# A graph attention kernel whose GpSimd waits for the first eight row gathers of a step before it issues the other eight

## What was changed

GpSimd waits, ahead of the ninth gather of each step, until the semaphore of the slot shows that the first eight of this step have landed (16 counts for each gather).

```diff
                     pool.wait_ge(slot_read, k - SLOTS + 1)
                 for j in range(SC):
                     c = k * SC + j
+                    if j == SC // 2:
+                        pool.wait_ge(landed[s], 16 * (k // SLOTS * SC + j))
                     pool.indirect_dma_start(msg[:, s, j, :], None, mem.h_table[:, :],
                                             bass.IndirectOffsetOnAxis(ap=mem.src_idx[:, c:c + 1].bitcast(u32), axis=0))\
                         .then_inc(landed[s], 16)
```

## The program it belongs to

```python
h = jnp.einsum('nf,fhd->nhd', x, W)
a_src = jnp.sum(h * att_src, axis=-1)
a_dst = jnp.sum(h * att_dst, axis=-1)
e = jax.nn.leaky_relu(a_src[src] + a_dst[dst], NEG_SLOPE)
e_max = jax.ops.segment_max(e, dst, num_segments=N)
e_exp = jnp.exp(e - e_max[dst])
denom = jax.ops.segment_sum(e_exp, dst, num_segments=N)
alpha = e_exp / (denom[dst] + 1e-16)
msg = h[src] * alpha[:, :, None]
out = jax.ops.segment_sum(msg, dst, num_segments=N)
```

## Where the time went without the edit

| | |
|---|---|
| time, median of 3 runs | 3996.14 us (3994.21 to 3997.22) |
| profiled execution: its own time, its span | 3998.92 us, 3997.2 us |
| attention's first gather, last gather start | 134.5 us, 1293.9 us |
| first start of the next stage's work on `room` | 1369.9 us |
| gathers of `h_table` rows | 784, DVE's first scores at 158.88 us |
| of them begun by 600 us | 335 |
| last gather of step 0: start, duration | 154.98 us, 0.95 us |
| last gather of step 21 | the 352nd, starts at 623.47 us |
| granted TensorE clock from 500 to 1000 us | 0.87 |
| DMA busy share from 500 to 1000 us | 0.51 |
| busy from 500 to 1000 us | PE 425, DVE 343, GpSimd 393 us |

### One profiled run, no edit

The page is one execution under the profiler, slowest core; times in us unless marked ns, Lnnn a source line. Parts: engine busy times, 40 slices in busy tenths (PEclk is TensorE's granted clock), DMA queues, the critical chain, the costliest instruction groups (busy, mean ns, idle before and its releaser), DMA issues. The chain is left out here.

```text
span 3997.2 us, 54347 instructions
## 1 busy us (share of the span) xinstructions
PE 3103.4 (78%) x13452; PEld 2305.2 (58%) x13453; DVE 1823.6 (46%) x3470; ACT 822.8 (21%) x1397; POOL 2070.2 (52%) x2020
## 2 busy tenths in 40 slices
PE   5378788888888674999904889999999874649991
PEld 4255565666666463666604777888888633425550
DVE  4466676666666652111156444444444425311114
ACT  5100000000000131322201332233232232113330
POOL 0677777777666054222204777777777400543330
PEclk8678888888888855999957999999999996669996
DMA  4455555544434124222235555555555201232225
GB/s 146 131 159 146 155 143 153 144 142 138 119 120 116 67 73 173 84 82 72 79 134 175 156 156 153 152 155 150 155 150 146 67 0 49 76 121 85 84 85 203
DMA packets 313072, 489.04 MB, mean 122 GB/s; under 512 B 54845, under 2 KB 212862, under 8 KB 312702
## 3 DMA queue, kind: packets, MB, share of 16 engines
q0 software_dynamic: 95232, 263.59, 22.4%
q1 hardware_dynamic: 199308, 194.22, 15.7%
q10 hardware_dynamic: 18388, 29.78, 2.2%
HBM read 404.96 MB, written 82.42 MB: 122 GB/s over the span
## 5 line engine op out<-in xcount | busy, mean ns | idle before, releaser
L808 POOL DMA_INDIRECT room<-h_table,src_idx x784 | 866.9, 1106 | 301.0 <-issue 235.5
L1850 POOL DMA_INDIRECT em_msg<-xn_table,src_idx x784 | 774.2, 988 | 368.7 <-issue 238.5
L1031 PE MATMUL at_ps<-room,at_member 128*128 128x264 f32 x2336 | 668.6, 439 | 34.9 <-DVE at_member L822 17.7
L1031 PEld LDWEIGHTS at_ps<-room,at_member 128*128 128x128 f32 x2336 | 476.4, 213 | 169.2 <-DVE room L915 47.1
L1931 PE MATMUL em_psa<-em_msg,em_member 128*128 128x256 f32 x2336 | 520.3, 379 | 1.3 <-DVE acc L1881 1.3
L1931 PEld LDWEIGHTS em_psa<-em_msg,em_member 128*128 128x128 f32 x2336 | 443.8, 190 | 61.9 <-DVE acc L1881 1.6
L1924 PE MATMUL em_pse<-em_We,em_attr_t 128*128 128x256 f32 x1552 | 371.2, 394 | 58.4 <-DVE em_msg L1875 58.3
L1875 DVE TENSOR_TENSOR em_msg<-em_pse,em_msg 128x1024 f32<-128x1024 f32 x196 | 230.6, 1218 | 327.0 <-DMA em_msg<-xn_table,src_idx 327.0
L1924 PEld LDWEIGHTS em_pse<-em_We,em_attr_t 128*128 128x128 f32 x1552 | 297.7, 197 | 109.4 <-DVE em_msg L1875 69.4
L1977 ACT ACTIVATE em_msg<-em_msg 128x1024 f32<-128x1024 f32 x196 | 207.3, 1058 | 710.0 <-DVE em_msg L1875 702.8
L1624 POOL DMA_INDIRECT y_table<-room,m0e_dest x112 | 107.3, 958 | 335.1 <-DVE room L1645 324.4
(11 more groups left out here) (362 smaller groups left out, 3739.3 us busy)
## 6 DMA issues: line engine op xcount, KB each, us to landing
at_dst_row<-dst_flat SPq DMA_DIRECT2D x98, 512.0 KB, 5.2
em_attr<-in_edge_attr_dram SPq DMA_DIRECT2D x97, 512.0 KB
room<-x_sorted SPq DMA_DIRECT2D x57, 516.0 KB, 3.4
room<-h_table,src_idx POOLq DMA_INDIRECT x784
at_resets<-reset_flat SPq DMA_DIRECT2D x784, 8.0 KB
m0c_rows<-y_table ACTq DMA_DIRECT2D x7, 1792.0 KB, 7.8
em_msg<-xn_table,src_idx POOLq DMA_INDIRECT x784
m1c_rows<-y_table ACTq DMA_DIRECT2D x7, 1792.0 KB, 10.2
```

The lines of the kernel that those rows point to most:

```text
L808: pool.indirect_dma_start(msg[:, s, j, :], None, mem.h_table[:, :], bass.IndirectOffsetOnAxis(ap=mem.src_idx[:, c:c + 1].bitcast(u32), axi ...
L1031: ins = nc.tensor.matmul(ps_a[:, which, 0:MSG], member[which][:, j, :], msg[:, s, c, :], start=(j == 0), stop=False)
L1850: pool.indirect_dma_start(msg[:, s, j, :], None, mem.xn_table[:, :], bass.IndirectOffsetOnAxis(ap=mem.src_idx[:, c:c + 1].bitcast(u32), ax ...
```

## A guess before measuring

The prediction took GpSimd's gathers to bound attention's first 29 steps, VectorE and TensorE the later ones. A pause of 1.9 us in each of 29 steps adds 55 us, giving 4050 us, range 4032 to 4072 us.

## On the chip

The kernel now needs 1.0% more time.

The kernel with the change takes 4039.43 us (median of 6 runs, 4036.05 to 4039.85), the kernel before 3997.54 us (6 runs): a ratio of 1.0102, 95% interval 1.0089 to 1.0115, or 42 us more.

What follows compares the result with a forecast made beforehand.

Steps and rivals of the forecast that it cites:

- The gathers lead at first, VectorE and TensorE later: Attention: GpSimd's gathers set the pace up to about 790 us; later VectorE and TensorE are behind, at 26.8 us a step.
- A pause costs 1.9 us: Between gather 8 and gather 9 of each attention step, an added landing costs 1.9 us of pause.
- the way to the other side: Attention's gathers: the pause clears queued transfers, 2.6 - 1.9 = 0.7 us a step gained, 20 us in all, 3976 us; faster 0.04.
- The gathers lead through 29 steps: Attention's first 29 steps: each added pause goes straight onto the path, 29 x 1.9 = 55 us.
- Behind these steps the delay is hidden and not given back: Attention after the 29 steps: steps of 26.8 us hide paused gathers of 24.5 us, and the added delay stays.
- The stage ends at a barrier, and the other gather loop is untouched: End of attention: all of the added delay reaches the end, and the other gather loop does not change.

Runs made afterwards that it cites:

- a shorter pause at the second: Against the kernel before, the wait stands ahead of each step's second gather, for the sixteen gathers of the step before: 4026.65 us, ratio 1.0064.

## Looking back

### Why the prediction was right, and where its terms were off

The forecast was slower, 4050 us (4032 to 4072); measured were 4039.43 us against 3997.54 us, 42 us more (36 to 46). The main cause of the outcome is the one named: GpSimd's gathers set the pace of attention's first 24 steps or so, and the wait puts one landing onto that path in each. A landing is the time from the end of a gather's instruction until its rows have arrived; the pause for it takes 2.1 us where the gap was 0.30 us. With a wait at the same place, but for gathers that had long landed, the kernel took 3998.59 us against 3999.98 us for the kernel before (ratio 0.9996); with the pause in steps 0 to 23 alone it took 4034.4 us (1.0095, or 34 us, 26 to 50); with the pause in steps 24 to 48 alone 4002.11 us (1.0005, or 2 us, -2 to 6).

- **The gathers lead at first, VectorE and TensorE later.** Right. In the kernel before VectorE waited for gathers in 20 of the first 24 steps and in none behind, and the 25 pauses behind cost nothing that can be told from scatter.
- **A pause costs 1.9 us.** Mis-sized, by a sixth. I read a landing of 2.0 us from the end of the last gather to the scores, and took a bit for longer ones. The pause was 2.09 us in the mean of steps 1 to 23, 1.79 us over the usual gap. Of that 0.1 to 0.2 us came back: sixteen gather instructions took 17.16 us, where they took 17.28 to 17.40 us in three kernels without a pause in these steps. What was left is 1.55 to 1.65 us a step. The prediction set this return at zero in its sum and named it only as the way to the other side, where it was to be 2.6 us; less than a tenth of that was real.
- **The gathers lead through 29 steps.** The other mis-sized term. The prediction put the boundary at step 28, whose scores start at 791.52 us and already waited for nothing. VectorE's own waits give it better: the last is at 670.33 us, of 0.20 us, in step 23. At step 28 the last gather had ended at 781.96 us, 9.6 us ahead of its scores, some 7.6 us more than a landing takes. The delay of the scores was 37 to 40 us at step 23 and grew no further. 24 steps of 1.55 to 1.65 us are 37 to 40 us, and the next stage started 38 to 40 us later; 29 x 1.9 us were 55 us. So both terms were too large, to the same side; the range was wide enough for it.
- **Behind these steps the delay is hidden and not given back.** Right, for a reason that the prediction had only in part. It set steps of 26.8 us against paused gathers of 24.5 us. Between steps 24 and 33 both take the same: the scores of the kernel before come every (916.24 - 693.46)/9 = 24.75 us, and the paused gathers take 24.74 us a step (from the last of step 24 at 731.71 us to that of step 33 at 954.33 us). With the pause VectorE goes on waiting for them through step 27 and again in steps 29, 32 and 33. That the delay neither grew nor shrank here is the luck of two equal paces. Where the pause ended with step 23, the trace shows some 3 us given back by step 33. Only behind it, where the scores come every 27.3 us, are the pauses hidden outright.
- **The stage ends at a barrier, and the other gather loop is untouched.** Right: the next stage starts 38 to 40 us later, and the gathers of the second graph layer, 784 as well, take 775.3 us after 774.2 us.

The Trainium skill, page "DMA: Bandwidth & Descriptors", section "Anatomy of one DMA — SWDGE (gpsimd) path", gives a transfer that GpSimd issues a fixed cost of about 2.0 us, most of it the confirmation that the last byte has been written, whatever its size. By that rule a pause for the last gather costs about the same however few gathers stand ahead of it. The traces agree with that where no large load is beside it: 2.09 us at the ninth gather with eight gathers issued ahead of it, 2.17 and 2.21 us with three pauses a step and four gathers between them. In size the measurement is larger: the instruction of 0.95 us and the pause of 2.09 us make 3.0 us from the issue on.

### What to carry to other kernels

A wait for a transfer that its own issuer has just started puts the whole landing onto the issuer's path. What that costs is the landing, less the usual gap, times the number of steps in which the issuer leads, and not times all steps. Count those steps by the consumer's waits in the timeline (where does it last wait for this transfer?), and not by mean paces over a longer stretch. The count is good to a few steps: the last wait is in step 23 of the kernel before, and in step 20 where only a free wait was added. Look also at what else is being loaded at the point where the wait stands. The wait itself was free where its condition had long been met.

### What the runs showed of the hardware that was not expected

- The length of a landing depends on what is beside it: 2.1 to 2.2 us at the ninth and thirteenth gather, and 4.44 us at the fifth gather, all with three pauses a step, where two loads of 512 KB had been issued on SyncE's queue some 2.5 us before the landing began. In the one step without these loads, the last, the pause at the fifth gather is 2.16 us too. The Trainium skill, page "DMA: Bandwidth & Descriptors", section "Queues, rings and completion order", has each DMA engine take turns, packet by packet, between the queues that it has work for; the 4.44 us go with that. No run moved or removed the loads.
- With the pause, and with its place, the length of the gather instructions changes. Sixteen of them took 17.28 to 17.40 us without one, 17.16 us with the pause at the ninth, 17.71 us with a shorter pause at the second, and 16.38 us with three pauses. In the kernel before, 68% of the gathers of steps 1 to 23 that took over 1.05 us overlapped one of VectorE's four multiplications of the rows (128x1024 from two operands, 1.21 us each); of those at 1.00 us or less 28% did. Their greater length is not why: in its first 0.95 us 67% of the long ones overlap one. But the comparison of VectorE that marks the members of a tile (128x1024, one tensor operand) stands out as well, with 30% of the long ones and 9% of the short. The Trainium skill, "GPSIMD Engine Reference", section "1. Specifications", says that GpSimd's interfaces to SBUF are shared with VectorE, with contention from instructions with two SBUF inputs. The overlap with the multiplications agrees, though the comparison stands out with one operand. It is a correlation in the trace: no run moved either, and the cause is open.
